# Row maxima of two heads by two 64-row matmuls on the two halves of TensorE's array, heads in the order 0, 2, 1, 3

**Profile.** One profiled execution on the slowest core, in us unless ns is written; L12 is line 12 of the kernel. 1 busy time (PEld: TensorE's weight loads), 2 busy tenths in 40 slices (PEclk: granted clock), 3 DMA queues, 4 the chain that ended last, 5 costly groups with the idle time before them and its releaser, 6 DMA issues. The chain is left out here.

```text
span 404.0 us, 5317 instructions
## 1 busy us (share of the span) xinstructions
PE 327.8 (81%) x1429; PEld 221.6 (55%) x1430; DVE 229.9 (57%) x481; ACT 199.0 (49%) x364; POOL 170.0 (42%) x142
## 2 busy tenths in 40 slices
PE   4847896779997999989999845009999999999991
PEld 1234533444554546554465535007888888888870
DVE  3556463477265563657443342534788878788850
ACT  1456454834666555645435412045666666666630
POOL 3204154023503651414133340325577777777641
PEclk9978599989998999999999985557999999999998
DMA  7435626980094038021303422003233333333320
GB/s 240 151 63 130 227 97 191 361 308 0 8 310 138 2 92 259 2 54 52 93 0 54 143 45 61 0 14 91 66 95 104 92 101 88 100 100 103 89 70 2
DMA packets 32873, 42.33 MB, mean 105 GB/s; under 512 B 6953, under 2 KB 24493, under 8 KB 32852
## 3 DMA queue, kind: packets, MB, share of 16 engines
q1 hardware_dynamic: 27204, 30.66, 25.1%
q0 software_dynamic: 4560, 11.16, 9.4%
q10 hardware_dynamic: 1088, 0.27, 0.4%
HBM read 33.19 MB, written 11.90 MB: 112 GB/s over the span
## 5 line engine op out<-in xcount | busy, mean ns | idle before, releaser
L1076 PE MATMUL bank<-prob,va 128*65 128x512 f32 x128 | 68.9, 622 | 5.4 <-ACT prob L635 5.3
L733 DVE TENSOR_REDUCE neg_max<-bank 128x1 f32<-128x512 f32 x64 | 41.5, 685 | 26.1 <-PE bank L974 25.4
L1063 PE MATMUL bank<-qa,ka 128*128 128x512 f32 x64 | 51.8, 810 | 2.5 <-DVE qb L727 2.5
L635 ACT ACTIVATE prob<-bank 128x512 f32<-128x512 f32 x64 | 37.9, 594 | 27.4 <-PE bank L1064 27.2
L1281 PE MATMUL fbank<-w_down,a_t 128*128 x184 | 43.5, 379 | 0.8 <-ACT a_t L1315 0.8
L1225 POOL DMA_INDIRECT out_dram<-yb,idx x23 | 32.6, 1418 | 26.1 <-DVE yb L1382 20.1
L1359 DVE TENSOR_TENSOR wg_lo<-w_gate,wg_hi 128x1024 fp32r<-128x1024 f32 x23 | 28.2, 1225 | 22.8 <-issue 13.3
L1281 PEld LDWEIGHTS fbank<-w_down,a_t 128*128 128x128 f32 x184 | 34.8, 189 | 6.4 <-issue 1.0
L1210 POOL DMA_INDIRECT hg<-h_d,idx x23 | 30.2, 1314 | 19.0 <-DMA idx<-slots_d 9.2
L471 POOL DMA_INDIRECT slots_d<-token,slot x16 | 15.9, 994 | 42.8 <-DVE slot L813 39.2
L1310 ACT ACTIVATE sg<-fbank 128x512 f32<-128x512 f32 x23 | 13.8, 598 | 41.0 <-PE fbank L1256 41.0
(11 more groups left out here) (189 smaller groups left out, 719.1 us busy)
## 6 DMA issues: line engine op xcount, KB each, us to landing
w_gate<-L_ffn_gate_w_dram SPq DMA_DIRECT2D x8, 512.0 KB, 7.9
w_up<-L_ffn_up_w_dram SPq DMA_DIRECT2D x8, 512.0 KB, 9.1
w_down<-L_ffn_down_w_dram SPq DMA_DIRECT2D x8, 512.0 KB, 8.2
w_down<-L_attn_x_dram SPq DMA_DIRECT2D x4, 512.0 KB, 6.6
xh_d<-w_down SPq DMA_DIRECT2D x4, 512.0 KB, 7.1
x<-xh_d SPq DMA_DIRECT2D x4, 512.0 KB, 5.9
res_d<-mod_d SPq DMA_DIRECT2D x1, 2048.0 KB
res_d<-x SPq DMA_DIRECT2D x4, 512.0 KB, 6.0
```

The source lines that it names most:

```text
L635: A(prob[:, s % 2, :], ST[s % 2][:, :], ACT.Exp, scale=SCALE).then_inc(exped, 1)
L733: V.tensor_reduce(neg_max[:, i:i + 1], X[2 + i % 2][:, :], AX.X, ALU.max, negate=True).then_inc(prep_dve.sem, 1)
L1063: T.matmul(ST[s % 2][:, :], ka[b % 2][:, hh // HPG, c], qa[b % 2][:, hh, :], start=True, stop=False)
L1076: T.matmul(O[hh % 2][0:DH + 1, :], va[b % 2][:, t, hh // HPG, :], prob[:, s % 2, :], start=(t == 0), stop=(t == TPB - 1)).then_inc(pved, 1)
```

**Old kernel.**

| what | value |
|---|---|
| median of 3 runs | 404.07 us (403.84 to 404.25) |
| span of the profiled execution | 404.0 us |
| TensorE (PE) busy | 327.8 us (81%) |
| VectorE (DVE) busy | 229.9 us (57%) |
| ScalarE (ACT) busy | 199.0 us (49%) |
| GpSimd (POOL) busy | 170.0 us (42%) |
| matmuls of the row maxima (line 974) | 64, 25.6 us busy |
| reductions of the row maxima (line 733) | 64, 41.5 us busy |
| first score of attention | at 45.6 us |

**Computes.**

```python
q = (h @ Wq.T).reshape(b, s, H, dh)          # H = 4 heads, dh = 64
k = (h @ Wk.T).reshape(b, s, G, dh)          # G = 2 groups; heads 0, 1 use group 0, heads 2, 3 group 1
v = (h @ Wv.T).reshape(b, s, G, dh)
scores = jnp.einsum('bghsd,bgtd->bghst', q, k) / np.float32(np.sqrt(dh))
attn = jax.nn.softmax(scores, axis=-1)
out = jnp.einsum('bghst,bgtd->bghsd', attn, v)
...
return x + out @ Wo.T
```

**Change tried.** The maxima of heads 0 and 2 (then 1 and 3) of one row tile are made together: head 0 or 1 from partitions 0 to 63 with the keys of group 0, head 2 or 3 from partitions 64 to 127 with the keys of group 1, into two banks. A pair waits for both reductions of the pair before. Instead of 16 steps max0 to max15 there are 8 pairs, and instead of 4 mask products 2, each for two heads. All four query heads are copied before the first pair, four pairs and v stand before maxt0, and the deal of the steps over attention changes. Attention takes the heads in the order 0, 2, 1, 3; Wo is loaded in four pieces so that its columns stand in that order. The diff leaves out one hunk, in which two waits on the last maxima or mask product get their new names.

```diff
--- before.py
+++ after.py
@@ -212,9 +212,10 @@
             row_mod = Stage("row_mod", ["scaled", "h"])
 
 
-            in_order = (["t0", "t1", "q0", "k", "max0", "max1", "q1", "max2", "max3", "v", "max4", "max5", "maxt0"]
-                        + ["max6", "max7", "max8", "max9", "maxt1", "max10", "max11", "max12", "max13", "maxt2",
-                           "max14", "max15", "maxt3"])
+            HEAD_AT = [0, 2, 1, 3]
+            PAIRS = HEADS // GROUPS * TPB
+            in_order = (["t0", "t1", "q0", "k", "q1", "max0", "max1", "max2", "max3", "v", "maxt0"]
+                        + ["max4", "max5", "max6", "max7", "maxt1"])
             before_attention = in_order.index("maxt0") + 1
             later = [(0, step) for step in in_order[before_attention:]]
 
@@ -224,9 +225,9 @@
                 at_ = [sum(counts_[:s_]) for s_ in range(STEPS + 1)]
                 return [steps_[at_[s_]:at_[s_ + 1]] for s_ in range(STEPS)]
 
-            usual = [2, 1, 1, 0, 0, 3, 2, 2, 2, 2, 3, 2, 3, 2, 1, 0]
+            usual = [2, 1, 1, 1, 0, 1, 1, 1, 2, 2, 1, 1, 1, 1, 0, 0]
             PREP = [deal(later + [(1, step) for step in in_order],
-                         [2, 3, 2, 3, 2, 1, 3, 3, 3, 4, 3, 3, 4, 2, 1, 0])]
+                         [1, 1, 1, 1, 1, 0, 3, 2, 1, 1, 1, 2, 2, 1, 1, 2])]
             PREP += [deal([(b + 1, step) for step in in_order], usual) for b in range(1, B - 1)]
             PREP += [[[] for _ in range(STEPS)]]
 
@@ -243,6 +244,7 @@
             prep_act = Stage("prep_act", ["t0", "t1", "q0", "q0_again", "q1", "q1_again", "ka0", "kb0", "ka1", "kb1", "k_hi",
                                           "q2", "q2_again", "q3", "q3_again", "v"])
             parts = {"q0": ["q0", "q1"], "q1": ["q2", "q3"], "k": ["k0", "k1"], "v": []}
+            parts.update({f"max{i}": [f"max{i}a", f"max{i}b"] for i in range(PAIRS)})
             prep_dve = Stage("prep_dve", [part for step in in_order for part in parts.get(step, [step])])
 
             close_pe = Stage("close_pe", ["wo0", "wo1", "t0", "t1", "logits", "prefix"])
@@ -299,7 +301,11 @@
                 sp.dma_start(*wmod_cols(slice(512, 6 * D))).then_inc(wmod_loaded, 16)
                 sp.dma_start(wk_raw, io["L0_attn_Wk"]).then_inc(raw_loaded, 16)
                 sp.dma_start(wv_raw, io["L0_attn_Wv"]).then_inc(raw_loaded, 16)
-                sp.dma_start(wo_raw, io["L0_attn_Wo"].rearrange("(o p) d -> p o d", p=P)).then_inc(raw_loaded, 16)
+                wo_heads = io["L0_attn_Wo"].rearrange("(o p) (g i c) -> o i p g c", p=P, g=GROUPS, i=HPG)
+                for o in range(KD):
+                    for i in range(HPG):
+                        sp.dma_start(wo_raw[:, o, i * P:(i + 1) * P].rearrange("p (g c) -> p g c", g=GROUPS),
+                                     wo_heads[o, i]).then_inc(raw_loaded, 16)
                 for e in range(2):
                     load_weights(sp, 0, e)
 
@@ -550,6 +556,7 @@
                         for dst in (ka, kb):
                             A(dst[p % 2][0:DH, g, :], X[1][g * DH:(g + 1) * DH, :], ACT.Copy).then_inc(prep_act.sem, 1)
                     wait(act, prep_dve, "k1", p - 1)
+                    wait(act, prep_pe, f"max{PAIRS - 1}", p - 1)
                     A(k_hi[DH:P, :], X[1][DH:P, :], ACT.Copy).then_inc(prep_act.sem, 1)
 
                 def prep_v(p):
@@ -724,13 +731,15 @@
                     if step.startswith("maxt"):
 
                         wait(dve, prep_pe, step, p)
-                        V.tensor_tensor(qb[p % 2][DH:MK, i, :].rearrange("r (t c) -> r t c", t=TPB),
-                                        X[1][0:TPB, i * P:(i + 1) * P].unsqueeze(1).to_broadcast([TPB, TPB, P]), mask[:, :, :],
-                                        ALU.mult).then_inc(prep_dve.sem, 1)
+                        V.tensor_tensor(qb[p % 2][DH:MK, :, :].rearrange("r (g j) (t c) -> r j g t c", g=GROUPS, t=TPB)[:, i],
+                                        X[1][0:TPB, 0:GROUPS * P].rearrange("r (g c) -> r g c", g=GROUPS).unsqueeze(2).to_broadcast([TPB, GROUPS, TPB, P]),
+                                        mask[:, :, :].unsqueeze(1).to_broadcast([TPB, GROUPS, TPB, P]), ALU.mult).then_inc(prep_dve.sem, 1)
                     elif step.startswith("max"):
                         i = int(step[3:])
                         wait(dve, prep_pe, step, p)
-                        V.tensor_reduce(neg_max[:, i:i + 1], X[2 + i % 2][:, :], AX.X, ALU.max, negate=True).then_inc(prep_dve.sem, 1)
+                        for g in range(GROUPS):
+                            c = (HPG * g + i // TPB) * TPB + i % TPB
+                            V.tensor_reduce(neg_max[:, c:c + 1], X[2 + g][:, :], AX.X, ALU.max, negate=True).then_inc(prep_dve.sem, 1)
                     elif step[0] == "t":
                         wait(dve, prep_act, step, p)
                         V.tensor_tensor(t_lo[:, i, :], X[i][:, :], t_hi[:, i, :].bitcast(f32), ALU.subtract).then_inc(prep_dve.sem, 1)
@@ -919,11 +928,12 @@
                     for k in range(KD):
                         last = T.matmul(X[1 + r][0:B, :], sc_t[:, k, :], wmod[:, k, r * 512:(r + 1) * 512], start=(k == 0), stop=(k == KD - 1))
                 last.then_inc(setup_pe.sem, 1)
-                pe.wait_ge(raw_loaded, 64)
+                pe.wait_ge(raw_loaded, 112)
                 for k in range(KD):
                     for o in range(KD):
                         T.transpose(O[k][:, o * P:(o + 1) * P], wq_raw[:, o, k * P:(k + 1) * P], ident[:, :])
-                        T.transpose(ST[0][:, k * D + o * P:k * D + (o + 1) * P], wo_raw[:, o, k * P:(k + 1) * P], ident[:, :])
+                        T.transpose(ST[0][:, k * D + o * P:k * D + (o + 1) * P],
+                                    wo_raw[:, o, k * P:(k + 1) * P], ident[:, :])
                     T.transpose(O[k][:, D:D + P], wk_raw[:, k * P:(k + 1) * P], ident[:, :])
                     last = T.transpose(O[k][:, D + P:D + 2 * P], wv_raw[:, k * P:(k + 1) * P], ident[:, :])
                 last.then_inc(setup_pe.sem, 1)
@@ -945,7 +955,7 @@
                     if step in ("t0", "t1"):
                         if step == "t0":
                             wait(pe, row_act, "hn3", p)
-                            wait(pe, prep_dve, "maxt3", p - 1)
+                            wait(pe, prep_dve, "maxt1", p - 1)
                             wait(pe, prep_dve, "q3", p - 1)
                             wait(pe, close_act, "t1", p - 3)
                             if p == 0:
@@ -953,26 +963,32 @@
                         turn(prep_pe, rows, int(step[1]))
                     elif step.startswith("maxt"):
                         hh = int(step[4])
-                        wait(pe, prep_dve, f"max{TPB * hh + TPB - 1}", p)
+                        wait(pe, prep_dve, f"max{TPB * hh + TPB - 1}b", p)
                         wait(pe, prep_act, "v", p)
-                        T.transpose(X[1][0:TPB, hh * P:(hh + 1) * P], neg_max[:, TPB * hh:TPB * (hh + 1)], ident[:, :]).then_inc(prep_pe.sem, 1)
+                        if hh > 0:
+                            wait(pe, prep_dve, "maxt0", p)
+                        for g in range(GROUPS):
+                            c = TPB * (HPG * g + hh)
+                            last = T.transpose(X[1][0:TPB, g * P:(g + 1) * P], neg_max[:, c:c + TPB], ident[:, :])
+                        last.then_inc(prep_pe.sem, 1)
                     elif step.startswith("max"):
 
 
                         i = int(step[3:])
-                        hh, st = i // TPB, i % TPB
-                        wait(pe, prep_act, f"q{hh}_again", p)
-                        wait(pe, prep_act, f"ka{hh // HPG}", p)
+                        st = i % TPB
+                        wait(pe, prep_act, "q3_again", p)
+                        wait(pe, prep_act, "k_hi", p)
                         if i == 0:
-                            wait(pe, prep_dve, f"max{STEPS - 2}", p - 1)
+                            wait(pe, prep_dve, f"max{PAIRS - 1}b", p - 1)
                             wait(pe, close_dve, "x1_1", p - 2)
-                        elif i == 1:
-                            wait(pe, prep_dve, f"max{STEPS - 1}", p - 1)
                             wait(pe, close_dve, "slot", p - 3)
                         else:
-                            wait(pe, prep_dve, f"max{i - 2}", p)
-                        T.matmul(X[2 + i % 2][:, :], qa[p % 2][0:DH, hh, st * P:(st + 1) * P], ka[p % 2][0:DH, hh // HPG, :],
-                                 start=True, stop=True).then_inc(prep_pe.sem, 1)
+                            wait(pe, prep_dve, f"max{i - 1}b", p)
+                        for g, keys in enumerate((ka[p % 2][0:DH, 0, :], k_hi[DH:P, :])):
+                            r = slice(g * DH, (g + 1) * DH)
+                            last = T.matmul(X[2 + g][:, :], qa[p % 2][r, HPG * g + i // TPB, st * P:(st + 1) * P], keys,
+                                            start=True, stop=True)
```

(13 more changed lines are left out.)

**Estimate beforehand.** The prediction took TensorE to set the pace from the first score to the end of attention; +6.5 at the start, -6.5 from pairs and -2.5 in the first block gave -2.5 us, so 401.5 us, range 395 to 407.5.

**Effect.** Change in run time: +1.4%.

The changed kernel took 410.01 us (408.38 to 411.60) against 404.16 us for the kernel before: the ratio is 1.014, 95% interval 1.010 to 1.018. The change makes the kernel about 1% slower. Three executions were in a slower state, one of the four of the kernel before here (413.61 us), one of its 19 in the second timing (415.01 us) and one of the four with the start alone (415.50 us); the ratios leave them out, and without them the medians are 404.07, 405.68 and 409.22 us instead of 404.16, 405.71 and 409.77. The profiled execution of after took 409.04 us and has a span of 406.6 us; the one of before has 404.0 us.

What follows compares the result with a forecast made beforehand.

Steps and rivals of the forecast that it cites:

- The late start: Start of attention: query copies, four lockstep pairs, then v move the first score from 45.6 to about 52 us, 6.5 lost.
- The saving in attention: Attention after the start: 28 pairs replacing 58 single maxima save 7 to 8 us, 6.5 in the sum after lockstep.
- 2 to 3 us in the first batch: First block of attention: head order 0, 2, 1, 3 and one pair moved ahead cut TensorE's idle 9.8 us.
- the 0.25 to 0.3 that the forecast began with: Attention outside the start: saving in us per pair if the array halves run side by side, 0.43 against 0.66 us.
- the 2 us of lockstep: Pairs in attention: each takes at least about 2 us, waiting for both reductions, which takes back a little of the saving.
- The way to the other side: Matmuls do not overlap or reductions hold TensorE nearly every step; start stays unpaid, near 407 us; chance of slower 0.31.

Runs made afterwards that it cites:

- the second timing: The changed kernel again, unedited, in rounds shared with the kernel before and the other follow-up runs: 409.43 against 405.71 us, ratio 1.0091 (1.0056 to 1.0127).

**Why the prediction was wrong.**

The cause of the slowdown is the start of attention: it loses 7.95 us, and attention becomes only 5.83 us shorter. The first score now waits for eight row maxima, of which its own head needs four (before, six stood ahead of it), in lockstep with their reductions and with v's projection behind them, and it moved from 45.62 to 53.57 us. The kernel before, with only its start put in this order (all query copies, then eight single maxima, then v), went from 405.71 to 409.77 us; the whole change takes 409.43 us. With v moved ahead of the pairs in the first batch alone, the first score came at 50.21 us and the changed kernel fell to 406.04 us, level with the kernel before.

**The late start, forecast as 6.5 us.** The mechanism was right, step by step: query copies, four pairs in lockstep, v behind them, then copy, transpose and mask product. It was sized too small: 7.95 us in the first trace, 8.9 in the second. The forecast took about 2 us a pair and had the fourth out near 44.5 us; at the low clock (0.50 from 40 to 54 us) a pair took 2.27 us, and the fourth was out at 45.43. Then v took 5.4 us, up to 50.8 us, not the 4.6 us (38.0 to 42.6) of before. What follows v took 2.8 us, against 3.0 before, although the mask product of two heads took 1.22 us instead of 0.68.

**The saving in attention, forecast as 6.5 us net from the 28 pairs behind the start and 2 to 3 us in the first batch.** This is the step that failed. From the first score to the last head copy attention became 5.83 us shorter, not 9:

| from one batch's last head copy to the next's (first: from the first score) | before | after | before with the start alone changed |
|---|---|---|---|
| first batch | 57.00 us | 52.62 us | 54.69 us |
| second | 49.50 us | 49.46 us | 48.04 us |
| third | 47.73 us | 46.29 us | 47.72 us |
| fourth (nothing to prepare) | 31.18 us | 31.21 us | 31.18 us |

At the forecast's 0.23 us a pair (6.5 us over 28) the 8 pairs in the third batch were to save 1.9 us, and the first two batches, with the other 20 and the 2 to 3 us, about 7.1 us. They saved 1.44 and 4.42 us.

The halves do work side by side: a pair holds TensorE 0.43 us, as estimated, against 0.66 for two single maxima. But a pair has both banks, so the next pair can't come before both reductions are done. Where pairs stand in successive steps, these are 1.97 us apart; steps with two single maxima, which had two banks in turn, stood 2.12 us apart. That is 0.15 us a pair, not the 0.23 by which the matmuls became shorter nor the 0.25 to 0.3 that the forecast began with. The forecast had the 2 us of lockstep in it, but held it against nothing: the old step was 2.12 us, so lockstep left 0.15 us of the gain. The trace shows the other 0.08 us: in these steps a pair starts 0.14 us after the reductions of the pair before and 0.40 us after the score's second matmul (62.04 to 62.44). Where the reductions were done earlier it starts after 0.32 us:

```profile
147.40 0.39 PE L1080 MATMUL bank<-qb,kb 68*128 68x512 f32 x1
147.72 0.50 PE L989 MATMUL bank<-ka,qa 64*128 64x512 f32 x1
```

The Trainium skill warns of this in kind (TensorEngine Tiling (Array Packing), PSUM Bottleneck): tiling makes the matmul faster, not the evacuation of its bank; here a pair's two reductions take 1.29 us and its matmuls 0.43. No run gave the pairs a second set of banks, so what they would gain with one isn't shown.

The third batch shows the gain at the full clock: 8 pairs, 1.44 us, 0.18 us each. With both matmuls of a pair put on one half of the array, one after the other, it took 47.53 us, so 1.24 of the 1.44 us come from running side by side. In the second batch the gain is gone. A part of that is the new deal: its last step in the first batch holds both the last pair for the second batch and the transpose of that pair's maxima, so the transpose waits 1.38 us for the reductions, and all of it falls behind the first batch's last head copy (106.19 us):

```profile
106.63 0.47 PE L989 MATMUL bank<-ka,qa 64*128 64x512 f32 x1
...
108.50 0.38 PE L972 MATMUL bank<-ident,neg_max 128*4 128x128 f32 x2 [1.38 <-DVE neg_max L742]
```

Waits of TensorE in after, from the first batch's last head copy to the second's (total, times, longest, in us), and after it the same of before:

```profile
PE bank L989 <- DVE x L774: 3.1, 1, 3.1
PE bank L972 <- DVE neg_max L742: 1.4, 1, 1.4
PE bank L989 <- DVE neg_max L742: 0.8, 1, 0.8
```

```profile
PE bank L1076 <- ACT prob L635: 3.1, 2, 2.3
PE bank L934 <- DVE qb L727: 0.9, 1, 0.9
PE bank L934 <- ACT w_down L531: 0.5, 1, 0.5
```

TensorE's busy time falls there by 1.03 us (44.91 to 43.88), and its listed waits grow from 4.5 to 5.3 us: the transpose of the maxima and a pair wait for reductions, 2.2 us that before did not have, in place of 1.4 us of others. The granted clock of that batch is 0.97 in both. No run changed the deal alone, so what another one would give back isn't shown.

In the first batch most of the forecast gain came, 4.38 us, but 2.3 us of it came also with the start alone, without pairs and with the heads in their old order. The 2 to 3 us forecast there for the new order of heads and a pair moved ahead of it were to come out of TensorE's idle time. It did fall, from 10.2 to 7.0 us, but with the start alone it was 7.4 us, so little of it can be credited to the order. Over all batches, 3.78 of the 5.83 us came with the start alone, 1.46 of them in the second batch, which then ran at a granted clock of 1.00.

Part of the first batch's gain was lost again to the clock: 0.85 there against 0.94 before, and with v ahead of the pairs 0.89 and 51.84 us. TensorE alone at the first batch's preparation of the second, before and then after:

```profile
67.82 0.47 PE L902 MATMUL bank<-t_hi,w_hi 128*128 128x512 f32 x1 [1.66 <-DVE t_lo L736]
68.13 0.39 PE L902 MATMUL bank<-t_hi,w_lo 128*128 128x512 f32 x1
68.36 0.40 PE L902 MATMUL bank<-t_lo,w_hi 128*128 128x512 f32 x1
```

```profile
73.45 0.77 PE L911 MATMUL bank<-t_hi,w_hi 128*128 128x512 f32 x1 [1.66 <-DVE t_lo L745]
74.01 0.63 PE L911 MATMUL bank<-t_hi,w_lo 128*128 128x512 f32 x1
74.44 0.63 PE L911 MATMUL bank<-t_lo,w_hi 128*128 128x512 f32 x1
```

After the same wait of 1.66 us the projection runs 0.23 us a matmul before and 0.43 us after. No run here separates what makes the clock fall in the one and not in the other.

**The way to the other side** that the prediction named was that the matmuls don't overlap, or that the reductions hold TensorE in nearly every step, and the start stays unpaid; it put that near 407 us, and gave a slower kernel a chance of 0.31. The direction came so, the mechanism in part: the matmuls overlap, the reductions hold up a pair in successive steps by 0.08 us and elsewhere in attention by up to 1.1 us, and most of the start was paid back, but not all.

**The sum.** Forecast: +6.5 - 9 = -2.5 us. Measured in the first trace: +7.95 - 5.83 = +2.12 us at the end of attention, and 2.6 us in the span; in the second +8.92 - 5.63 = +3.29 us, and 4.0 us in the span. The medians of the two timings differ by 5.9 and 3.7 us; the profiled execution of the first (409.04 us) was among the lower of its four. What makes up the rest of the 5.9 us isn't shown.

**What to carry to other kernels.**

Before two matmuls are put side by side, ask who empties their banks: if the pair takes both banks of a double buffer, the period becomes matmul plus both reductions, and the gain is what is left of the old period, not what the matmul got shorter. Here the step was 1.97 us, against 2.12 us before, although the matmuls became 0.23 us shorter. A step that makes operands for several consumers at once also makes the first consumer wait for all of them. At the start of this kernel little hid that: work that doesn't depend on the chain (here v's projection), put ahead of it instead of behind, brought the first score 4.3 us earlier and the time down by 3.4 us. Nor should the last pair and the transpose of its maxima be dealt into one step: the transpose then waited 1.38 us for the reductions. Price both sides from the period of the old steps and from the time of the first consumer.

**What was not expected of the hardware.**

The low clock can last through busy work: with both matmuls of a pair on one half, TensorE ran at a granted clock of 0.50 for four successive stretches of 5 us, busy in 4.26 to 5.00 us of each; it had fallen about 2 us after a wait of 3.04 us. The second batch took 61.4 us instead of 49.5. The changed kernel had a 3.08 us wait at the same place and was back at the full clock some 4 us after it. What kept the clock low isn't shown. The two kernels differ by 0.20 us a pair in TensorE's work, yet by 14.6 us in time, 12.0 us of it in that one batch.
